# Reordering the first transfers of an attention and mixture-of-experts layer: x tiles, head weights, zeros

**Profile.** How to read it: one execution, slowest core, us unless ns; L and a number is a source line. 1 busy time by engine, 2 the same in 40 slices (tenths; PEclk the granted TensorE clock), 3 DMA queues, 4 the chain that set the end, 5 groups by cost and what they waited for, 6 DMA issues and landing times.

```text
span 2441.2 us, 41450 instructions; the slowest of 8 cores (2422.8 to 2441.2 us)
## 1 busy us (share of the span) xinstructions
PE 2007.4 (82%) x15321; PEld 1440.2 (59%) x15321; DVE 948.9 (39%) x2398; ACT 834.3 (34%) x1107; POOL 211.9 (9%) x294
## 2 busy tenths in 40 slices
PE   5899999999999999988884189778687787786860
PEld 3577777777777777777442066555465464564540
DVE  5454544545454545433454723222131131221117
ACT  5455455554645555566454010000000000000005
POOL 0000000000000000010001101201111111111010
PEclk9999999999999999999997589989898898998985
DMA  9885767757585857599788969999999999999997
GB/s 247 157 119 95 116 94 112 108 105 104 105 110 99 112 97 113 88 147 113 176 212 163 146 137 226 250 224 225 231 228 219 246 219 222 240 227 222 234 265 278
DMA packets 65493, 416.78 MB, mean 171 GB/s; under 512 B 10162, under 2 KB 10708, under 8 KB 37460
## 3 DMA queue, kind: packets, MB, share of 16 engines
q0 software_dynamic: 30816, 243.55, 63.3%
q1 hardware_dynamic: 33120, 169.88, 21.4%
q10 hardware_dynamic: 1364, 0.70, 0.1%
HBM read 586.34 MB, written 153.09 MB: 303 GB/s over the span
## 4 chain that ended last, share of the span: by engine, by line
PE 63%; DMA 14%; another core or an unknown queue 7%; DVE 7%; issue 3%; ACT 3%; DVEq 2%; ACTq 1%; POOL 0%; SPq 0%; POOLq 0%
PE pA L692 19%; DMA s_w1c<-w 9%; PE pS L612 9%; PE pF L646 8%; PE pY L1293 6%; PE pG L1278 6%; PE pV L1278 5%; PE pF L659 4%; DMA s_w2c<-w 2%; DVEq L361 1%; DVE s_oh L1218 1%; PE pF L511 1%; PE pH L491 1%; DMA sc_acc<-s_ye,s_idx 1%
## 5 line engine op out<-in xcount | busy, mean ns | idle before, releaser
L798 ACT ACTIVATE s_et<-pS,s_bias 128x1024 bf16<-128x1024 f32 x512 | 570.2, 1114 | 463.9 <-PE pS L612 460.5
L692 PE MATMUL pA<-s_v,s_et 128*128 128x257 bf16 x4096 | 547.2, 274 | 18.4 <-DVE s_oc L717 8.0
L692 PEld LDWEIGHTS pA<-s_v,s_et 128*128 128x128 bf16 x4096 | 388.9, 98 | 134.1 <-issue 61.8
L1330 ACT ACTIVATE s_gs<-pG 128x512 bf16<-128x512 f32 x128 | 76.4, 597 | 863.4 <-PE pG L1278 863.4
L1278 PE MATMUL pG<-s_xgT,s_w1c 128*128 128x256 bf16 x2048 | 259.0, 290 | 130.9 <-DMA s_w1c<-w 129.2
L1278 PEld LDWEIGHTS pG<-s_xgT,s_w1c 128*128 128x128 bf16 x2048 | 211.5, 104 | 170.8 <-issue 135.2
L612 PE MATMUL pS<-s_qt,s_kt 128*128 128x256 bf16 x2048 | 307.2, 273 | 2.3 <-ACT s_et L798 2.0
L1293 PE MATMUL pY<-s_w3c,s_hb 128*128 128x512 bf16 x1024 | 255.5, 407 | 23.2 <-DMA s_w3c<-w 23.1
L1362 DVE TENSOR_TENSOR s_hb<-pV,s_gs 128x512 bf16<-128x512 f32 x128 | 88.4, 691 | 470.9 <-PE pV L1278 470.3
L1278 PE MATMUL pV<-s_xgT,s_w2c 128*128 128x256 bf16 x2048 | 238.8, 276 | 16.1 <-DMA s_w2c<-w 16.1
L1278 PEld LDWEIGHTS pV<-s_xgT,s_w2c 128*128 128x128 bf16 x2048 | 202.0, 99 | 57.7 <-issue 21.5
(11 more groups left out here) (228 smaller groups left out, 1560.5 us busy)
## 6 DMA issues: line engine op xcount, KB each, us to landing
sc_w<-w POOLq DMA_DIRECT2D x102, 1024.0 KB, 10.7
s_w1c<-sc_w SPq DMA_DIRECT2D x34, 1024.0 KB, 18.7
s_w2c<-sc_w SPq DMA_DIRECT2D x34, 1024.0 KB, 25.6
s_w3c<-sc_w SPq DMA_DIRECT2D x34, 1024.0 KB, 34.2
s_w1c<-w POOLq DMA_DIRECT2D x30, 1024.0 KB, 45.7
s_w2c<-w POOLq DMA_DIRECT2D x30, 1024.0 KB, 54.3
s_w3c<-w POOLq DMA_DIRECT2D x30, 1024.0 KB, 63.2
s_xstage<-x SPq DMA_DIRECT2D x16, 512.0 KB, 9.1
```

The costliest lines, as they stand in the source:

```text
L692: ins = t.matmul(pA[qt][:, 0:257], s_et[q % 4][:, i * 256 + qt * 128: i * 256 + qt * 128 + 128], s_v[h % 2][:, kt * 257:(kt + 1) * 257], s ...
L798: s.activation(s_et[q % 4][:], pS[q % 2][:], AF.Exp, bias=s_bias[:, h % 2:h % 2 + 1], scale=SCALING).then_inc(exp_s, 1)
L1330: s.activation(s_gs[c % 2][:, k * 512:(k + 1) * 512], pG[k][:], AF.Silu).then_inc(silu_s, 1)
```

**Old kernel.**

| what | us |
|---|---|
| time, median of 3 | 2580.75 |
| time, lowest to highest | 2443.47 to 2627.81 |
| profiled execution, its own time | 2442.69 |
| profiled execution, span of the slowest core | 2441.2 |
| TensorE busy | 2007.4 |
| VectorE busy | 948.9 |
| ScalarE busy | 834.3 |

**Reference program.**

```python
def attn(X):                                  # per head
    A1 = Q1 @ K1.T * scaling;  A2 = Q2 @ K2.T * scaling
    O = (softmax(A1) - lam * softmax(A2)) @ V
    return rmsnorm(O) * (1 - LAMBDA_INIT) @ Wo.T

def ffn(h):                                   # 16 experts, 256 tokens each
    probs = softmax((silu(h @ router_w1) @ router_w2).T)
    weights, idx = top_k(probs, 256)
    out = (silu(h[idx] @ w1) * (h[idx] @ w2)) @ w3 * weights
    return zeros.at[idx].add(out)             # the sum that needs zeros

x = x + layernorm(attn(layernorm(x)))
x = x + layernorm(ffn(layernorm(x)))
```

**Modification.**

`attn_pool` runs on GpSimd, `head_sync` on SyncE. Head 0's weights are issued behind the first two pairs of x tiles instead of the first pair. The second head's V weights and the router weights, and behind them the first cast, wait until 12 tiles are normalised, and the second cast until 8 projections are finished. The zeros of `sc_acc` wait for the statistics of all 16 tiles.

```diff
@@ head_sync (SyncE) @@
         y.wait_ge(zero_v, 1)
+        y.wait_ge(xst_v, NT // 2)
         for tt in range(NT):
             y.dma_start(sc_acc.ap()[tt * 128:(tt + 1) * 128, :], s_zero[:]).then_inc(acc_zero, 16)
@@ attn_pool (GpSimd) @@
-        g.wait_ge(x_in[0], 32)
+
+        for p in range(2):
+            g.wait_ge(x_in[p], 32)
         g.dma_start(s_wq[:], w_heads[0].ap()[0]).then_inc(wq_in, 16)
         g.dma_start(s_wk[:], w_heads[1].ap()[0]).then_inc(wk_in, 16)
         g.dma_start(s_wv[0][:], w_heads[2].ap()[0]).then_inc(wv_in[0], 16)
-        g.wait_ge(xst_v, 4)
+        g.wait_ge(xn_s, 12)
         g.dma_start(s_wv[1][:], w_heads[2].ap()[1]).then_inc(wv_in[1], 16)
         g.dma_start(s_rw1b.ap().rearrange("p (c f) -> p c f", c=ND),
                     rw1.ap().rearrange("(c p) f -> p c f", p=128)).then_inc(rw_in, 16)
         g.wait_ge(zero_v, 1)
         g.dma_start(s_rw2z[:, 112:128], rw2[:]).then_inc(rw_in, 16)
-        g.wait_ge(xn_s, 8)
         cast_matrix(g, 0)
-        g.wait_ge(xn_s, 12)
+        g.wait_ge(qk_t, 8)
         cast_matrix(g, 1)
```

**Forecast.** In the first 100 us, where the change acts, the kernel was taken as bound by how early TensorE gets its first projection, then by TensorE itself. Sum: 2443 - 1 (start) + 4 (zeros) = 2446 us; range 2430 to 2600 us.

**After the run.** The kernel now needs 0.84% more time.

The changed kernel is slower: the ratio to the kernel before is 1.0084, with a 95% interval of 1.0065 to 1.0103. Its six times lie between 2463.21 and 2472.45 us (median 2465.53), the comparable ones of the kernel before at 2442.54, 2443.47 and 2447.22 us. The slowest core of the profiled execution went from 2441.2 (core 4) to 2462.6 us (core 6), 21.4 us more.

A forecast was written before the change was run, and what follows sets the result against it.

The forecast's parts named there:

- The sum: Whole run: 2443 us, less 1 for the first projection's start, plus 4 for the late zeros, makes 2446 us.
- The front: Before the first projection: third x pair gains 5 to 8 us, weights land later; start moves -4 to +2 us, likeliest -1.
- the term of the zeros: Start of the attention: zeros end near 103 us, VectorE waits for them before its eviction; delay 0 to 8 us, likeliest 4.
- The rival that was named: Attention's first evictions: late zeros, casts and head 1's weights slow one another, some 50 us more, 2495 us; chance 0.04 (slower by over 2%).

**Why the prediction was wrong.**

**Main cause.** The changed kernel is 0.84% slower (0.65 to 1.03%), because VectorE waits 27.1 us at the start of the attention until the zeros of the sum are written (21.2 to 29.4 us on the eight cores; no such wait before). Its first eviction of the attention comes at 127.30 instead of 105.19 us, and most of that delay lasts to the end: the slowest core ends 21.4 us later. The wait needs two of the change's delays together, that of the zeros and that of GpSimd's casts with the two weight loads ahead of them (the second head's V weights and the router weights). With the zeros late alone the time is 1.0001 of the kernel before (0.9978 to 1.0023). With the zeros early and the rest as changed no core waits for them (one comparable time, 2463.74 us, beside 2460.11 to 2463.38 of the kernel before). With the zeros and head 0's weights late but the casts and the two weight loads early the time is 1.0008 (0.9991 to 1.0024). With zeros, casts and the two weight loads late, and head 0's weights as before, the whole loss is back: 1.0075 (1.0053 to 1.0097). Together the late zeros and casts leave the transfer engines at a share of 0.19 from 40 to 60 us, where they were full before (1.11), and what they no longer do there they do later, ahead of the end of the wait.

**The sum: right sign, wrong size.** The prediction reckoned with 3 us more in all, 2446 us; the two profiled executions differ by 21.4 us. That the measured 2465.53 us lies within the stated range, 2430 to 2600 us, is no merit of the sum: the range was drawn for the spread of the unchanged kernel's times.

**The front: nearly right.** The prediction expected the third pair of x tiles 5 to 8 us earlier, the weights later, and the first projection moved by -4 to +2 us, likeliest -1. The pair's statistics begin 6.4 us earlier (23.08 to 16.69 us), and the projection begins 1.02 us later (31.80 to 32.82 us), after 5.34 us of waiting for the weights. What the x tiles gained the weights gave back, as the prediction had said: the projection needs both.

**The step that failed: the term of the zeros.** The prediction let the zeros be issued at about 67 us, gave them the 36.32 us that their issues took in the old place, so that they "would end near 103 us", and counted a delay of 0 to 8 us, likeliest 4. The start was right (68.04 us). The delay was 22.1 us. By the prediction's own figures the zeros would even have been written before the eviction at 105.19 us, so its 4 us were a guess on top. Two things went wrong in this term:

- The length of the issuing was taken for the length of the writing. In the changed kernel the issues took only 24.59 us and were over at 92.6 us, but the zeros landed 20.2 us after their issue in the median and 35.8 us at most, which reaches to 127 us. With only the zeros late, and the casts early, the zeros were issued from 68.8 us on and landed 6.7 us after issue in the median, 11.5 at most: the same bytes, at another time of landing. The kernel before could have shown this in advance. There the zeros' issues were over at 74.96 us, but they landed 39.0 us after issue in the median and 44.3 at most, the last near 100.5 us (56.2 + 44.3), less than 5 us ahead of the eviction at 105.19 us.
- The prediction named two casts beside the zeros, but gave them no time, and did not look at the stretch that the change empties. The casts were put back from 39.4 and 55.1 to 57.9 and 60.0 us and took 19.1 and 25.3 us to land; from 60 to 80 us the transfer engines were full (1.09) at only 123 GB/s. The zeros had to share the engines with that. An estimate from the rates of the last section (127 us of one engine for a MB of casts, 49 for a MB of zeros): two casts of 1.05 MB and 8.39 MB of zeros are some 42 us of all 16 engines; begun at 57.9 us they end near 100 us, with nothing yet counted for the weights and for the third cast, which is issued at 110.01 us.

The Trainium skill, page "DMA: Bandwidth & Descriptors", section "Rules for kernel authors", says that spreading transfers over the queues of several engines brings no bandwidth, since all run on the same 16 transfer engines and interleave. The traces agree: the zeros come from SyncE's queue and the casts from GpSimd's, and still the zeros' median landing goes from 6.7 to 20.2 us when the casts and the weights issued with them run beside them.

**The rival that was named was the right mechanism.** The prediction's other way was that late zeros, casts and head 1's weights slow one another until the first evictions wait; it priced that at 50 us and gave 0.04 to a loss of more than 2%. In kind it is what happened, at 22 us; the part of head 1's weights in it was not tried alone.

**Why the wait is there at all.** VectorE needs no zeros in the attention. It waits because the buffer from which the zeros are read lies where the second head's key buffer will be. With the zeros as late as in the changed kernel but read from memory of their own, and the wait put behind the attention, the first eviction stands at 108.00 us on the slowest core and the time is 1.0024 of the kernel before (0.9995 to 1.0053). So the wait carries most of the loss; whether the congestion itself costs another 0.2% (later weights for head 1; the projection waits 3.30 us for them) stays open, as the interval includes none. The Trainium skill, page "DMA: Bandwidth & Descriptors", section "Rules for kernel authors", advises to issue a transfer early and to wait for it late; here the late wait alone took away most of what the late issue had cost.

The wait also stands earlier than the shared memory asks. The query buffer, which VectorE writes first, is not the shared one; the key buffer is first written 47 us later, in the kernel before at

```profile
152.23 0.69 DVE L518 CAST s_kt<-pF 128x512 bf16<-128x512 f32 x1 [0.98 <-PE pF L646]
```

A wait put just ahead of that write was not tried. It need not be enough: in the kernel with a buffer of their own the zeros end, on core 4, near 179 us (last issue at 99.5 us, landing up to 79.4 us later), and the key buffer is first written at 155.45 us there.

**What to carry to other kernels.**

Before putting several transfers back at once, look at the share of the transfer engines in the stretch that they leave, and add up what must then land ahead of the next wait. Here putting back the zeros alone cost nothing (1.0001), as the casts kept the engines at work in the place they left; putting back both cost 0.75 to 0.84%. Ask of every wait whether it is for the data or for the memory, and for which buffer; here one for the memory could be taken out of the way with a buffer of its own. And the end of a queue's issues is not the end of its transfers (92.6 and 127 us here): read the time from issue to landing.

**What the hardware showed that was not expected.**

- The casts from float32 to bfloat16 are dear. From 110 to 128 us of the changed kernel, GpSimd's queue, with the third cast in it, moved 1.05 MB in 46.4% of the time of the 16 engines, and SyncE's queue, with the rest of the zeros, 1.10 MB in 21.1%. That is 127 and 55 us of one engine for each MB (46.4% of 16 x 18 us over 1.05). In the kernel with only the zeros late, from 70 to 93 us, the zeros moved 7.14 MB in 95.6% of the engines' time, 49 us for each MB.
- The last zeros are held up by casts to come. In the changed kernel the third cast is issued at 110.01 us and lands 14.8 us later, and the last zeros land at 127 us. In the kernel with a buffer of their own for the zeros nothing holds the attention, so the casts that it releases keep coming (109.72, 120.28 and 127.93 us on core 4), and from 130 to 170 us GpSimd's queue takes 101.7% of the engines' time and SyncE's 2.3%; there a landing takes up to 79.4 us. So the 27 us of waiting are not what the zeros would take in any case: the wait also stopped the attention, and with it the casts that would have delayed them. This is read from the traces; the third cast was not moved by itself.
- The kernel before took 2460.11 to 2463.38 us on one occasion and 2436.57 to 2449.29 us on the others. The record numbers the chip 1 on that occasion and 13 in the later experiments; whether the chip is the cause was not tried. In the kernel with only the zeros late, measured on the first occasion, the time from the first up-projection of the experts to the last down-projection on core 4 is 970.8 us (2384.3 - 1413.5), against 954.1 us (2364.2 - 1410.1) on core 4 of the kernel before; ahead of it there are only 3.4 us more. Ratios were therefore taken only within an occasion.
